# Moving an expert's row list behind the first tile, and unread products between four transposes

## The chip, the cores and the metric

One core of a Trainium2 chip runs the kernel. The metric is the device time of one execution in microseconds, lower is better; several executions are timed and their median is quoted. The profiled execution is one more, and carries the trace. TensorE is PE in the profile (PEld are its weight loads), VectorE is DVE, ScalarE is ACT, GpSimd is POOL.

## The reference, cut to what matters

A linear-attention layer with two layer norms over 4096 tokens of 256 features is followed by a mixture of eight experts. The stretch at issue lies where the second part begins.

```
Sm = softmax(xf @ Wr + br)                 # 4096 x 8
G_t, idx_t = top_k(Sm.T, k)                # each expert takes its 512 best tokens
tokens = xf[idx]                           # gather of rows
mid = silu(tokens @ Wu + bu)               # 256 -> 682, weights shared by two experts
out = mid @ W_down + b_down                # 682 -> 256
y = zeros.at[idx].add(G * out)             # scatter with add
x = layernorm(x + y)
```

## The kernel before, in words

Each engine has its own program, written out in order, and engines meet on semaphores. Nothing reorders the instructions of one engine; the order in the source is the order of execution.

The choice of the 512 tokens is made for the experts in two halves of four. The first half is searched before anything else; its thresholds, and each token's place, are known when `choose(0, ...)` on DVE ends. The second half is searched by ten rounds on the side: `guess(r)` on DVE compares the probabilities with seven candidates, `count_second(r)` on PE adds the counts over partitions in one product of seven columns, and `settle(r)` on DVE turns them into the next threshold. The second half is needed only from expert 2 on.

For each expert e of the first half the row list is made so: `spread(e)` on DVE writes one-hot tiles (four instructions, of which the last writes 128x4096 elements into `hot`, shown as `ht_all` in the trace), `lists(e)` on PE multiplies 32 of them with `pay`, and `numbers(e)` on DVE turns the product into `idx`. POOL's `gather(e)` then fetches 4 x 128 rows of `table` into `xg` with four indirect DMAs. `turn(e)` on PE transposes the rows (eight transposes, two for each of the four gathered tiles), ACT copies them to `xgt`, and `expert(e)` on PE runs the up products: six tiles f, of which the first five have two products of 512 columns each, and the last a few narrow ones. A product of 512 columns in f32 is recorded as two MATMUL rows, called passes here; a transpose is one. Then follow `lists(e + 2)`, `turn(e + 1)` and the down products.

`warm(count, width)` issues products of `ident` and `wup_s` into PSUM bank 5, which nobody reads. They stand in PE's order like any other product; `BLK` is 512, so `warm(1, BLK // 2)` is one of 256 columns. Ahead of the first expert PE's order before the change is `lists(0)`, five warm products, `lists(1)`, `turn(0)`, `count_second(0)`, half a warm product, and then expert 0. For expert 0, `turn(0)` waits for each gathered tile k on a semaphore of its own, `s_first[k]`.

Behind this stretch the experts follow one another on PE. From expert 4's last products on, their results are added to `ysum` by POOL, read back, normalised and written out.

Of the kernel before, what the change touches and what calls it, by code (L numbers as in the profile page):

```python
# [42 lines left out]
BLK = TB * P  # L43
# [11 lines left out]
KT = KSEL // P  # L55
# [79 lines left out]
def build(nc, x, xt, xtq, wqkv, bq, bv, wp, wpn, cols, rows, wr, wup, bup, wdn, cst, steps, out):  # L135
    with ExitStack() as ctx:
# [480 lines left out]
        def _(pe):  # L617
# [150 lines left out]
            def warm(count, width):  # L768

                for _ in range(count):  # L770
                    pe.matmul(ps[:, 5, 0:width], ident, wup_s[:, 0, 0:width], start=True, stop=True)
# [13 lines left out]
            def count_second(r):  # L785

                pe.wait_ge(s_cnt2, r + 1)
                pe.matmul(ps[:, 7, 0:CAND2], same[:], cnt2[:], start=True, stop=True).then_inc(s_tot2, 1)
# [6 lines left out]
            def lists(e):  # L795


                if e:
                    pe.wait_ge(s_hot, e + FIRSTS)
                for s in range(NT):  # L800
                    if e == 0 and s % (NT // FIRSTS) == 0:
                        pe.wait_ge(s_hot, s // (NT // FIRSTS) + 1)
                    mm = pe.matmul(ps[:, 6, 0:2 * KT], hot[:, :, s], pay[:, s].rearrange("p w k -> p (w k)"),  # L803
                                   start=(s == 0), stop=(s == NT - 1))
                mm.then_inc(s_idmm, 1)

            def turn(e):

                if e:

                    pe.wait_ge(s_gat[e % 2], 16 * KT * (e // 2 + e % 2))
                for k in range(KT):
                    if e == 0:
                        if k == KT // 2:
                            warm(1, BLK // 2)
                        pe.wait_ge(s_first[k], 16)
                    for c in range(C):
                        mm = pe.transpose(ps[:, 2 + c, k * P:(k + 1) * P], xg[:, e % 2, k, c * P:(c + 1) * P], ident)
                mm.then_inc(s_xtmm, 1)

            def expert(e):
                last = e == E - 1
                pe.wait_ge(s_xt, C * e + C)
                if e % GS == 0:
                    pe.wait_ge(s_wup, 16 * (e // GS) + 16)
                for f in range(FT):

                    pe.wait_ge(s_mid, e * FT + (f + 1))
                    for c in range(C):
                        if f < FT - 1:  # L830
                            mm = pe.matmul(ps[:, f % 2, :], wups[e // GS % 2][:, c, f * P:(f + 1) * P], xgt[:, c, :],  # L831
                                           start=(c == 0), stop=(c == C - 1))
                        else:
                            for side in range(2):
                                at = side * SIDE
                                mm = pe.matmul(ps[at:at + FR, f % 2, 0:HALVES].rearrange("p (a k) -> p a k", a=2),
                                               wups[e // GS % 2][:, c, f * P:F],
                                               xgt[:, c, :].rearrange("p (a b k) -> p b a k", a=2, b=2)[:, side],
                                               start=(c == 0), stop=(c == C - 1), tile_position=(0, at))
                    mm.then_inc(s_umm, 1)  # L840
                    if e == 0 and f == 1:
                        count_second(1)
                    if e < 2 and f in (3, FT - 1):
                        count_second(2 + 4 * e + f // 4)
                    if e == 2 and f == 1:
                        totals_of(1)
                    if e == 2 and f == 3:
                        places_of(1)
                if e + 2 < E and e != 2:
                    lists(e + 2)  # L850
                if not last:
                    if e:

                        pe.wait_ge(s_y, e * KT + 2)
                    turn(e + 1)
                pe.wait_ge(s_wdn, 48 * e + 48)
                for pair in range(KT // 2):
                    for j in (2 * pair, 2 * pair + 1):
                        if e:

                            pe.wait_ge(s_y, (e - 1) * KT + (j + 3))
                        if pair and not last:

                            pe.wait_ge(s_xt, C * (e + 2))
                        for f in range(FT - 1):
                            if j == 0:
                                pe.wait_ge(s_mid, e * FT + (f + 3))
                            pe.matmul(ps[:, down_bank(e, j), 0:D], mid[:, f, j * P:(j + 1) * P], wdns[e % 2][:, f, :],  # L868
                                      start=(f == 0), stop=False)
                    if pair == 0:  # L870
                        pe.wait_ge(s_mid, e * FT + (FT + 2))
                    for side in range(2):
                        at = slice(side * SIDE, side * SIDE + FR + 1)
                        pe.matmul(ps[:, down_bank(e, 2 * pair + side), 0:D], mid[at, FT - 1, pair * P:(pair + 1) * P], wdns[e % 2][at, FT - 1, :],  # L874
                                  start=False, stop=True, tile_position=(side * SIDE, 0)).then_inc(s_dmm, 1)
                    if e < 2:
                        count_second(4 + 4 * e + pair)
                    if e == 2 and pair == 0:
                        lists(4)
# [1 line left out]
            warm(2, BLK)  # L881
            warm(1, BLK // 2)
            lists(0)
            warm(5, BLK)
            lists(1)
            turn(0)
            count_second(0)
            warm(1, BLK // 2)

            pe.wait_ge(s_midone, 1)  # L890
            for e in range(E):
# [3 lines left out]
        def _(dve):  # L895
# [296 lines left out]
            def guess(r):  # L1192

                dve.wait_ge(s_thr2, r + 1)
                at = S_STEP2 + r * CAND2
                dve.tensor_tensor(cand2[:], thr2[:, 0:1].bitcast(I32).to_broadcast([P, CAND2]), stp[:, at:at + CAND2].bitcast(I32),
                                  ALU.bitwise_or).then_inc(s_cand2, 1)
                dve.wait_ge(s_cand2, r + 1)
                for q in range(CAND2):
                    last = dve.tensor_scalar(junk2[:, q, :], sv2[:], cand2[:, q:q + 1].bitcast(F32), 0.0, ALU.is_ge, ALU.add,  # L1200
                                             accum_out=cnt2[:, q:q + 1])
                last.then_inc(s_cnt2, 1)
# [34 lines left out]
            def gates(e):  # L1237
                if e == 0:
                    for j in range(KT):
                        dve.wait_ge(s_first[j], 16)  # L1240
                else:
                    dve.wait_ge(s_gat[e % 2], 16 * KT * (e // 2 + e % 2))
                dve.tensor_copy(gate[:, e, :].unsqueeze(2), xg[:, e % 2, :, D + e:D + e + 1]).then_inc(s_gate, 1)

            def expert(e):
                if e == 2:
                    dve.wait_ge(s_thr2, ROUNDS2 + 1)
                    choose(1, sv2[:], thr2[:, 0:1])
                    gates(e + 1)
                    spread(e + 2)  # L1250
                else:
                    if e:
                        spread(e + 2)
                    if e < 2:
                        for r in range(2 + 4 * e, 4 + 4 * e):
                            guess(r)
                            settle(r)
                    numbers(e + 2)
                    gates(e + 1)

                dve.wait_ge(s_ybfree, e + 2)
                for j in range(KT):
                    if e < 2 and j % 2 == 0:
                        guess(4 + 4 * e + j // 2)
                    dve.wait_ge(s_dmm, KT * e + (j + 1))
                    dve.tensor_scalar(yb[:, j, :], ps[:, down_bank(e, j), 0:D], gate[:, e, j:j + 1], None, ALU.mult).then_inc(s_y, 1)  # L1266
                    if e == 2 and j == 1:
                        numbers(e + 2)
                    if e < 2 and j % 2:
                        settle(4 + 4 * e + j // 2)  # L1270
# [5 lines left out]
            dve.wait_ge(s_svmm, 2)  # L1276
            dve.tensor_copy(sv2[:], ps[:, 7, 0:P]).then_inc(s_sv2, 1)
            dve.wait_ge(s_sv2, 1)
            spread(1)
            guess(0)  # L1280
            numbers(1)
            settle(0)
            gates(0)
            guess(1)
            spread(2)
            settle(1)
            for e in range(LATE):
                expert(e)

# [394 lines left out]
```

## Time and profile before

| | |
|---|---|
| median of 3 runs | 415.5 us (414.69 to 416.49) |
| profiled execution | 415.69 us, span of its instructions 413.9 us |
| PE busy | 354.0 us, 86% of the span |
| DVE busy | 236.3 us |
| POOL busy | 171.5 us |
| mean granted TensorE clock | 0.929 of full |
| chain that ended last | PE 56%, POOL 14%, DVE 14%, issue 7%, DMA 5% |

The span runs from the first to the last instruction; the time of an execution is 1.8 us more. A busy share is an average over stages with different limits, so the stretch around the change has to be read by itself. The granted clock has two levels here, 1.0 (2.4 GHz) and 0.5 (1.2 GHz); a value between them is a mean over a stretch.

### The profile page before, as it was taken

What the parts mean: (1) busy time and instruction counts of PE and PEld (TensorE: products, weight loads), DVE (VectorE), ACT (ScalarE), POOL (GpSimd) and SP (SyncE); (2) the same over time, 40 slices, a digit from 0 to 9 for tenths busy, and PEclk for the clock granted to TensorE, in tenths of its full rate; (3) what the DMA queues carried; (4) which work ended last, traced back from release to release, by engine and by line L of the source; (5) the groups of instructions that cost most, each with busy time, mean ns of one, the idle gap of its engine ahead of it and who ended that gap; (6) DMA issues with size and microseconds to landing.
All of it is one profiled execution on the core that took longest, in us unless ns stands there. A gap on an engine that the chain in (4) does not pass through costs nothing.

```text
span 413.9 us, 5760 instructions
## 1 busy us (share of the span) xinstructions
PE 354.0 (86%) x1699; PEld 243.4 (59%) x1699; DVE 236.3 (57%) x867; ACT 149.5 (36%) x358; POOL 171.5 (41%) x259
## 2 busy tenths in 40 slices
PE   8999999999998992115989999999999999999800
PEld 6878886666776661002636758485767667474600
DVE  0776567576788998887856475623040404946140
ACT  2333332345676895431023041312213040956000
POOL 0040025001458897000531363607445367577772
PEclk9999999999999997555969999999999999999965
DMA  8864634600033555990120273606544369966220
GB/s 253 266 224 145 209 116 141 225 17 2 26 105 128 170 183 185 35 127 16 37 68 2 56 133 108 118 6 146 128 102 59 90 98 354 346 194 214 91 86 36
DMA packets 50400, 52.17 MB, mean 126 GB/s; under 512 B 12305, under 2 KB 43202, under 8 KB 50370
## 3 DMA queue, kind: packets, MB, share of 16 engines
q1 hardware_dynamic: 44418, 40.67, 34.5%
q0 software_dynamic: 5952, 11.15, 12.3%
q8 instruction: 13, 0.21, 0.2%
q14 instruction: 17, 0.14, 0.2%
HBM read 33.84 MB, written 17.96 MB: 125 GB/s over the span
## 4 chain that ended last, share of the span: by engine, by line
PE 56%; POOL 14%; DVE 14%; issue 7%; DMA 5%; ACT 1%; POOLq 0%; DVEq 0%; SPq 0%; ACTq 0%
PE ps L831 11%; PE ps L868 11%; PE ps L634 7%; PE ps L658 6%; PE ps L650 5%; PE ps L803 3%; PE ps L731 3%; POOL heads L1589 2%; DVE qexp L1107 2%; POOL rstd L1515 2%; DMA heads<-ysum,idx 2%; PE ps L744 2%; DMA ysum<-yb,idx 2%; DVE heads L1297 2%; PE ps L874 2%
## 5 line engine op out<-in xcount | busy, mean ns | idle before, releaser
L1557 POOL DMA_INDIRECT xg<-table,idx x32 | 32.3, 1008 | 82.1 <-DVE idx L1234 47.6
L1446 ACT ACTIVATE ht_all<-ps,bup_s 128x512 f32<-128x512 f32 x40 | 27.4, 684 | 90.0 <-PE ps L831 90.0
L1564 POOL DMA_INDIRECT ysum<-yb,idx x20 | 34.3, 1715 | 29.2 <-DVE yb L1266 24.6
L831 PE MATMUL ps<-xgt,wup_s 128*128 128x512 f32 x80 | 37.8, 629 | 0.1
L868 PE MATMUL ps<-ht_all 128*128 128x256 f32 x160 | 36.3, 382 | 0.0
L868 PE MATMUL ps<-wdn_s,ht_all 128*128 128x256 f32 x160 | 36.2, 381 | 0.0
L831 PE MATMUL ps<-xgt,ht_all 128*128 128x512 f32 x80 | 35.9, 600 | 0.0
L634 PE MATMUL ps<-wqkv_s,heads 128*128 128x264 f32 x128 | 33.7, 412 | 0.7 <-DMA heads<-xt 0.7
L744 PE MATMUL ps<-wp_s,turned 128*128 128x264 f32 x128 | 33.7, 385 | 0.0
L868 PEld LDWEIGHTS ps<-ht_all 128*128 128x128 f32 x160 | 29.8, 190 | 5.1 <-issue 1.4
L868 PEld LDWEIGHTS ps<-wdn_s,ht_all 128*128 128x128 f32 x160 | 29.8, 190 | 4.4 <-issue 0.7
L1266 DVE TENSOR_SCALAR yb<-ps,gate 128x256 f32<-128x256 f32 x20 | 8.8, 479 | 38.9 <-PE ps L874 38.9
L650 PE MATMUL ps<-h_all,heads 128*128 128x258 f32 (+1 forms) x128 | 30.5, 382 | 0.5 <-DVE heads L943 0.4
L658 PE MATMUL ps<-ht_all,wqkv_s 128*128 128x512 f32 x64 | 30.2, 593 | 0.0
L634 PEld LDWEIGHTS ps<-wqkv_s,heads 128*128 128x128 f32 x128 | 26.1, 205 | 5.8 <-DMA wqkv_s<-wqkv 0.9
L831 PEld LDWEIGHTS ps<-xgt,wup_s 128*128 128x128 f32 x80 | 15.4, 200 | 19.6 <-issue 19.6
L650 PEld LDWEIGHTS ps<-h_all,heads 128*128 128x128 f32 x128 | 24.0, 190 | 5.0 <-issue 0.9
L831 PEld LDWEIGHTS ps<-xgt,ht_all 128*128 128x128 f32 x80 | 14.6, 190 | 18.0 <-issue 15.6
L1507 POOL TENSOR_TENSOR ve<-mv,cs 128x2 f32<-128x2 f32 (+1 forms) x34 | 9.3, 272 | 37.8 <-ACT z L1394 32.9
L1370 ACT ACTIVATE heads<-heads 128x512 f32<-128x512 f32 x16 | 10.1, 630 | 38.9 <-DVE heads L935 38.9
L1515 POOL TENSOR_TENSOR rstd<-ve,cs 128x2 f32<-128x2 f32 (+1 forms) x34 | 23.8, 700 | 0.2
L744 PEld LDWEIGHTS ps<-wp_s,turned 128*128 128x128 f32 x128 | 22.0, 191 | 2.3
(205 smaller groups left out, 667.8 us busy)
## 6 DMA issues: line engine op xcount, KB each, us to landing
h_all<-x SPq DMA_DIRECT2D x8, 512.0 KB, 5.3
ht_all<-xtq SPq DMA_DIRECT2D x8, 512.0 KB, 3.7
table<-x SPq DMA_DIRECT2D x32, 128.0 KB, 1.7
ysum<-x SPq DMA_DIRECT2D x32, 128.0 KB, 1.8
h_all<-ysum SPq DMA_DIRECT2D x8, 512.0 KB, 8.9
out<-h_all SPq DMA_DIRECT2D x8, 512.0 KB, 4.1
heads<-xt SPq DMA_DIRECT2D x7, 512.0 KB, 3.9
wdn_s<-wdn SPq DMA_DIRECT2D x4, 640.0 KB
```

Source lines behind the costliest of these rows:

```text
L634: mm = pe.matmul(ps[:, bank + u, 0:D + E], ht_ring[:, j // 2, c, at:at + P], wqkv_s[:, c, D:W_V], start=(c == 0), stop=(c == C - 1))
L650: mm = pe.matmul(ps[:, 2 + c, 0:HC], key[:, back % 4, u, c * P:(c + 1) * P], h_all[:, bass.ds(i * 8 + (2 * back + u), 1), :].rearrange("p ...
L658: mm = pe.matmul(ps[:, m, :], wqkv_s[:, c, m * P:(m + 1) * P], ht_all[:, c, bass.ds(n * BLK, BLK)], start=(c == 0), stop=(c == C - 1))
L731: mm = pe.matmul(ps[:, 2 + t % 2, c * (P + HH):(c + 1) * (P + HH)], qt[:, c, t * P:(t + 1) * P], kvk[:, c, :], start=True, stop=True)
L744: mm = pe.matmul(bank, turned[:, (t - 1) % TB, c, :], wp_s[:, c, :], start=False, stop=(c == C - 1))
L803: mm = pe.matmul(ps[:, 6, 0:2 * KT], hot[:, :, s], pay[:, s].rearrange("p w k -> p (w k)"), start=(s == 0), stop=(s == NT - 1))
L831: mm = pe.matmul(ps[:, f % 2, :], wups[e // GS % 2][:, c, f * P:(f + 1) * P], xgt[:, c, :], start=(c == 0), stop=(c == C - 1))
L868: pe.matmul(ps[:, down_bank(e, j), 0:D], mid[:, f, j * P:(j + 1) * P], wdns[e % 2][:, f, :], start=(f == 0), stop=False)
L1446: act.activation(mid[:, f, :], ps[:, f % 2, :], ACT.Silu, bias=bup_s[:, e // GS, f:f + 1]).then_inc(s_mid, 1)
L1515: pool.tensor_tensor(rstd[:, tile, first:last], ve[:, t, first:last], cs[:, C_HALF:C_HALF + last - first], ALU.pow).then_inc(s_rs, 1)
L1557: pool.indirect_dma_start(out=xg[:, e % 2, j, :], out_offset=None, in_=table[:, :], in_offset=bass.IndirectOffsetOnAxis(ap=idx[:, e, j:j + ...
L1564: pool.indirect_dma_start(out=ysum[:, :], out_offset=bass.IndirectOffsetOnAxis(ap=idx[:, e, j:j + 1], axis=0), in_=yb[:, j, :], in_offset= ...
```

## The change

On PE, `lists(1)` moves from its place between `lists(0)` and `turn(0)` to a place inside expert 0, behind its first up tile (f = 0). `count_second(0)` moves from behind `turn(0)` to ahead of it, and `count_second(1)` from inside expert 0 to ahead of it. `turn(0)` gets one and a half warm products ahead of each of its tiles 1, 2 and 3 (before: half a product ahead of tile 2). The warm products around it become six, three, one and two of full width, in place of five and a half one. On DVE, `guess(0)`, `settle(0)` and `guess(1)` move ahead of `spread(1)`; `settle(1)`, `gates(0)` and `guess(2)` come next, and only then `numbers(1)` and `spread(2)`. Round 2's `guess` is taken out of expert 0 accordingly.

```
-                        if k == KT // 2:
+                        if k:
+                            warm(1, BLK)
                             warm(1, BLK // 2)
                         pe.wait_ge(s_first[k], 16)
...
-                    if e == 0 and f == 1:
-                        count_second(1)
+                    if e == 0 and f == 0:
+                        lists(1)
...
             lists(0)
-            warm(5, BLK)
-            lists(1)
+            warm(6, BLK)
+            count_second(0)
+            warm(3, BLK)
             turn(0)
-            count_second(0)
-            warm(1, BLK // 2)
+            warm(1, BLK)
+            count_second(1)
+            warm(2, BLK)
...
                         for r in range(2 + 4 * e, 4 + 4 * e):
-                            guess(r)
+                            if r > 2:
+                                guess(r)
                             settle(r)
...
+            guess(0)
+            settle(0)
+            guess(1)
             spread(1)
-            guess(0)
+            settle(1)
+            gates(0)
+            guess(2)
             numbers(1)
-            settle(0)
-            gates(0)
-            guess(1)
             spread(2)
-            settle(1)
```

PE's order before, from the end of `lists(0)` to the third up tile of expert 0 (the line numbers are those of the source: 803 is `lists`, 771 `warm`, 818 a transpose of `turn`, 788 `count_second`, 831 an up product; a row may stand for several products of one kind):

```order
196 L771 MATMUL ps<-wup_s,cs 128x512 x5
197 L803 MATMUL ps<-pay,ht_all 128x8 x32
198 L818 MATMUL ps<-cs,xg 128x128 x4
199 L771 MATMUL ps<-wup_s,cs 128x256
200 L818 MATMUL ps<-cs,xg 128x128 x4
201 L788 MATMUL ps<-cnt,same 128x7
202 L771 MATMUL ps<-wup_s,cs 128x256
203 L831 MATMUL ps<-xgt,wup_s 128x512 x4
```

PE's order of the changed kernel over the same place, where 819 and 832 are the lines of the transposes and up products; the group of rows 200 to 202 comes twice more, up to row 208:

```order
196 L771 MATMUL ps<-wup_s,cs 128x512 x6
197 L788 MATMUL ps<-cnt,same 128x7
198 L771 MATMUL ps<-wup_s,cs 128x512 x3
199 L819 MATMUL ps<-cs,xg 128x128 x2
200 L771 MATMUL ps<-wup_s,cs 128x512
201 L771 MATMUL ps<-wup_s,cs 128x256
202 L819 MATMUL ps<-cs,xg 128x128 x2
...
209 L771 MATMUL ps<-wup_s,cs 128x512
210 L788 MATMUL ps<-cnt,same 128x7
211 L771 MATMUL ps<-wup_s,cs 128x512 x2
212 L832 MATMUL ps<-xgt,wup_s 128x512 x2
213 L803 MATMUL ps<-pay,ht_all 128x8 x32
```

Ahead of the first up product stood five wide and two half-wide warm products and the 32 products of `lists(1)`; now fifteen wide and three half-wide ones stand there, and `lists(1)` comes behind the first two up products.

DVE's order of the changed kernel from the start of the second search to the one-hot tiles of expert 2 (1199 and 1203 are `guess`, 1210 and 1213 `settle`, 1220 to 1229 `spread`, 1246 `gates`, 1235 and 1237 `numbers`; the words in brackets are the semaphores waited on):

```order
420 L1199 TENSOR_TENSOR cand<-thr,stp 128x7 [waits s_thr2,s_sv2]
...
423 L1210 SCALAR_TENSOR_TENSOR thr<-ps,cand 128x7 [waits s_tot2]
...
431 L1229 TENSOR_TENSOR ht_all<-part_f,iotas 128x4096
432 L1210 SCALAR_TENSOR_TENSOR thr<-ps,cand 128x7 [waits s_tot2]
433 L1213 TENSOR_REDUCE thr<-thr 128x1 [waits s_kept2]
434 L1246 COPY gate<-xg 128x4 [waits s_first2,s_first3,s_first1,s_first0]
435 L1199 TENSOR_TENSOR cand<-thr,stp 128x7 [waits s_thr2]
...
439 L1237 SCALAR_TENSOR_TENSOR idx<-idp 128x4 [waits s_idp]
...
443 L1229 TENSOR_TENSOR ht_all<-part_f,iotas 128x4096
444 L1210 SCALAR_TENSOR_TENSOR thr<-ps,cand 128x7 [waits s_tot2]
```

In the kernel before, `spread(1)` came first, then `guess(0)` and `numbers(1)`, and `settle(0)` only behind them. What moved is the first of the two wide one-hot instructions, which now stands behind a wait for `count_second(0)`, and `idx` of expert 1, which now stands behind a wait for `count_second(1)` and for the gathered rows.

## Rows read from the trace of the kernel before

**Rows 1.** The page: span, granted clock in tenths in 40 slices

```profile
span 413.9 us, 5760 instructions
...
PEclk9999999999999997555969999999999999999965
```

**Rows 2.** Busy time by stretch, then granted clock, DMA share and GB/s

```profile
199.90:208.00 8.10, 7.76 (x52) 4.65 (x51) 5.88 (x24) 0.00 (x0) 6.07 (x5) 1.00 0.22 58
208.60:214.90 6.30, 5.87 (x10) 2.82 (x11) 5.12 (x22) 1.40 (x3) 2.80 (x3) 0.50 0.32 86
...
222.93:327.00 104.07, 104.07 (x562) 70.30 (x560) 40.16 (x172) 23.84 (x40) 46.69 (x36) 1.00 0.42 89
```

**Rows 3.** PE's waits from 199.8 to 374 us: total, times, longest

```profile
PE ps L818 <- DMA xg<-table,idx: 1.2, 2, 0.8
```

**Rows 4.** PE in order of time from the end of `lists(0)`: start, us

```profile
199.88 4.54 PE L771 MATMUL ps<-wup_s,cs 128*128 128x512 f32 x10
...
204.25 2.03 PE L803 MATMUL ps<-pay,ht_all 128*128 128x8 bf16 x32
...
208.89 0.69 PE L818 MATMUL ps<-cs,xg 128*128 128x128 f32 x2 [0.84 <-DMA xg<-table,idx]
209.37 0.21 PE L788 MATMUL ps<-cnt,same 128*128 128x7 bf16 x1
209.44 1.20 PE L771 MATMUL ps<-wup_s,cs 128*128 128x256 f32 x2
210.79 5.80 PE L831 MATMUL ps<-xgt,wup_s 128*128 128x512 f32 x8
```

**Rows 5.** PE at the end of expert 0's up products

```profile
222.93 2.13 PE L803 MATMUL ps<-pay,ht_all 128*128 128x8 bf16 x32
224.92 1.07 PE L818 MATMUL ps<-cs,xg 128*128 128x128 f32 x8
225.83 0.38 PE L868 MATMUL ps<-wdn_s,ht_all 128*128 128x256 f32 x1
```

**Rows 6.** PE over the up products of expert 1

```profile
236.08 7.11 PE L831 MATMUL ps<-xgt,wup_s 128*128 128x512 f32 x16
...
245.99 2.02 PE L803 MATMUL ps<-pay,ht_all 128*128 128x8 bf16 x32
```

**Rows 7.** ACT's copies of the first transposed rows

```profile
209.62 1.07 ACT L1441 COPY xgt<-ps 128x512 f32<-128x512 f32 x2 [19.71 <-PE ps L818]
```

**Rows 8.** POOL's gathers in order of time, and their landing

```profile
200.72 1.31 POOL L1557 DMA_INDIRECT xg<-table,idx  x1 [36.91 <-DVE idx L1234]
202.34 2.17 POOL L1557 DMA_INDIRECT xg<-table,idx  x1 [0.30 <-issue]
...
206.06 0.95 POOL L1557 DMA_INDIRECT xg<-table,idx  x1 [0.30 <-issue]
...
226.24 0.95 POOL L1557 DMA_INDIRECT xg<-table,idx  x1 [14.23 <-PE ps L818]
...
DMA to landing us min/median/max: 2.7/2.8/4.0
```

**Rows 9.** DVE in order of time: `spread(1)`, `guess(1)`, `spread(2)`, `idx`

```profile
201.38 2.29 DVE L1226 TENSOR_TENSOR ht_all<-part_f,iotas 128x4096 bf16<-128x4096 bf16 x1
...
210.11 0.16 DVE L1196 TENSOR_TENSOR cand<-thr,stp 128x7 int32<-128x7 int32 x1
...
212.18 0.29 DVE L1217 TENSOR_TENSOR eq<-four_f,cs 128x128 f32<-128x128 f32 x1
...
212.90 2.28 DVE L1226 TENSOR_TENSOR ht_all<-part_f,iotas 128x4096 bf16<-128x4096 bf16 x1
...
225.30 0.16 DVE L1234 SCALAR_TENSOR_TENSOR idx<-idp 128x4 int32<-128x4 f32 x1
```

**Rows 10.** The chain that ended last, from expert 4's products on

```profile
322.52 4.51 PE ps L868 x20
327.72 0.87 DVE yb L1266 x2
```

## The prediction

> **What bounds the kernel now.** I read the page first: the span is 413.9 us, and the granted clock is at 9 tenths or more in nearly all of the 40 slices [rows 1]. One of the exceptions, the slice from 207 to 217 us at 6 tenths, is where the change lies. The busy times by stretch say what kind of stage follows: from 222.93 to 327 us PE is busy for 104.07 of 104.07 us at the full clock, while DVE is busy for 40 and POOL for 47 [rows 2]. From there to the tail PE alone sets the pace. The list of waits agrees: from 199.8 to 374 us PE waited for another engine's work 1.2 us in all, for the gathered rows of expert 0 [rows 3]. The chain that ended last runs over PE's down products up to expert 4's and then goes over to DVE's `yb` [rows 10], and what comes behind starts from those results. So whatever the stretch before 222.93 us gains or loses shifts all that follows by the same amount; I see no slack that could swallow it.
>
> PE's own order in the stretch [rows 4]: from 199.88 us ten warm passes, at 204.25 `lists(1)`, then transposes that wait for gathered rows (0.84 us for the last of them), the count, half a warm product, and at 210.79 the first up product. The clock was 1.00 from 199.9 to 208 us and 0.50 from 208.6 to 214.9 us [rows 2]: it fell while PE waited and transposed, and the first eight up passes took 5.80 us [rows 4]. The reader is to see two losses here, the waits and the slow passes, and how small they are beside what the change puts in.
>
> **The change part by part.** I walk PE's order from 199.88 us, at the full clock.
>
> Unit prices. A pass of 512 columns: ten from 199.88 to 204.25 are 4.37 us, 0.437 each [rows 4], so a wide warm product, two passes, is 0.87 and a half-wide one 0.44. Eight transposes and the start of the next work: 224.92 to 225.83 [rows 5], 0.91. `lists`: 222.93 to 224.92, 1.99 [rows 5]. A count: 209.37 to 209.44 even at the low clock [rows 4], I take 0.05. The up products of an expert with two counts inside, all at the full clock: 236.08 to 245.99 [rows 6], 9.91 us.
>
> 1. Six warm products, count, three more: 9 x 0.874 + 0.05 = 7.92, to 207.80 us. The count must not wait: `guess(0)` starts where `spread(1)` started, near 200.7 us, and one `guess` is 210.11 to 212.18, 2.07 us [rows 9], so it is done at about 202.8, and the count comes at 205.1.
> 2. `turn(0)`: 0.91 of transposes and 3 x 1.31 of warm products, 4.84, to 212.64. The gathered rows are no term. Before, the four issues began at 200.72, 202.34, once in between, and 206.06 [rows 8], and the second one took 2.17 in place of 0.95 beside DVE's wide one-hot instruction of 2.29 us [rows 8, 9]. That instruction now comes later, so the last issue begins at about 204.8, and lands 2.8 us on, at 207.6 [rows 8]; tile 3 is wanted at 212.4.
> 3. Warm, count, two warm: 3 x 0.874 + 0.05 = 2.67, to 215.31. ACT's copies run beside it: they began 0.2 after the last transpose's row would end at the full clock and took 1.07 [rows 7], so `xgt` is ready near 214.0 and is hidden. `guess(1)` can start when the count at 205.1 is settled, ends near 208, and its count at 213.5 finds it done. Expert 0 so begins at 215.31 and not at 210.79: **+4.5 us**.
> 4. Up products of expert 0: 9.91 and not 12.14 (210.79 to 222.93 [rows 4, 5]), since no wait breaks PE's stream and I expect the clock to stay at 1.00: **-2.2 us**. One count fewer stands in them, which is under 0.1.
> 5. `lists(1)` behind the first up tile: **+2.0 us**, no longer in item 1. It doesn't wait: `spread(1)` starts when `guess(1)` is done near 208 and needs 0.7 and 2.29 us, so `hot` is ready at 211, and the products come at 217.
>
> The sum: 4.5 - 2.2 + 2.0 = **+4.3 us** at the point that stood at 222.93. Another way to the same number: ten and a half wide products more, 9.2 us, against 5.0 us of waits and slow passes that go. The unread products are not hidden by anything, as PE is the engine that everything waits for, and the waits that they stand in were 1.2 us.
>
> The bounds of the unknown price, a warm product between two transposes: nothing at all if it only filled a wait, but the waits were 1.2 us in all [rows 3], so at least 3.9 - 1.2 us of the 3.9 there are new; and at the low clock up to 0.60 a pass of 256 columns (1.20 for two) [rows 4], twice the price. I take the full-clock one, as PE doesn't stop.
>
> DVE behind it: `numbers(1)` now waits for PE's `lists(1)`, done at 219.05. With the 0.54 us that `idx` needed behind `lists(2)` (224.92 to the end of the row at 225.30 [rows 5, 9]) the list of expert 1 is ready at 219.6, 13 us later than it was. `spread(2)` is queued behind it and ends 3.0 us on, at 222.6; it was ready at 215.2 [rows 9], and PE wants it at 227.2. The settling of round 2 stands behind it, for a count that PE issues at 224.3. Neither is late. POOL's four issues for expert 1 start between 0.3 and 0.8 us after `idx` (226.24 against 225.46 for the larger [rows 8, 9]), at 1.25 us each, so the last begins between 223.7 and 224.2, lands at 226.5 to 227.0, and with the 1.2 us of one stretched issue at up to 228.2. `turn(1)` wants the rows at 229.2. That leaves about 1 us of slack, the tightest spot of the change.
>
> The Trainium skill (SBUF: State Buffer, the section on who interferes with whom) says that the port pair that DVE and GpSimd share is an exclusive lock, and that a VectorE instruction with two SBUF inputs holds off a GpSimd one that reads SBUF until it is finished. The row of 2.17 us agrees in kind [rows 8]. By the rule the issue beside `spread(2)` could be held for all of 2.29 us, and the rows would land at up to 229.3; the sum would grow by 0.1 us.
>
> Result: 415.69 us of the profiled execution + 4.3 = 420.0. The median of the runs shown is 0.2 lower, 415.5, so I predict **419.8 us**.
>
> **The rivals.**
>
> *A: the clock falls anyway.* What brought it down at 208.6 us the rows don't settle: narrow list products, transposes and two short waits came just before it. If the narrow work did it rather than the waits, the clock may fall inside the changed `turn(0)` too, or behind `lists(1)` in expert 0. The price is that of before, 2.2 us or a little more, so 422 us. Against it: ahead of each transpose pair there are three wide passes, and the same 32 list products at 222.93 and 245.99 did not lower the clock [rows 2]. The Trainium skill (TensorE: Matmul & The Clock Gate, HAM oscillation) puts such falls down to waits between bursts of products. By that rule the changed order, which has none, keeps its clock; item 4 would stand as it is. 12%.
>
> *B: expert 1's rows are late.* A second stretched issue or a landing of 4.0 in place of 2.8 us [rows 8] eats the slack of 1 us and leaves 0.2 to 1.4 us of wait on PE ahead of `turn(1)`; 420 to 421.2 us. 12%.
>
> *C, on the other side: unread products that cost half.* If a warm product between work that is read took one pass's time, 0.44 us, the 10.5 added ones would be 4.6 us, below the 5.0 that goes, and the kernel would end near 415.2, not slower. It decides from 0.46 us a product down. Against it: ten warm passes in a row took 4.37 us, the price of the products that are read (7.11 us for sixteen, overlaps included [rows 6]). 3%.
>
> *D: the change is absorbed later.* If a stage behind 223 us waited for a transfer with a fixed date, part of the 4.3 us would be swallowed, and 417 would do. Against it: PE has no wait there and DMA is busy to 0.42 [rows 2, 3]. 4%.
>
> **How the numbers follow.** My forecast, PE's order at its own prices, has 69%, A 12, B 12, C 3, D 4. What a measurement of this kernel can tell from no change is about 0.5%, 2.1 us. The forecast, A and B lie beyond it on the slow side; C is within it; D may fall on either side of it. With a little for the scatter of the runs (0.9 us about their median) I give slower 0.93, same 0.05, faster 0.02. The range starts at 418.3, 1.5 below the forecast for prices a tenth too high and scatter, and ends at 422.3, where A lies.
>
> **What would show it.** The first up product near 215.3 us of the changed trace; a granted clock of 1.00 from 195 us on; four transpose pairs spaced by 1.3 us without a wait on DMA; `lists(1)` 1.75 us behind the first up product and 2.0 long; `lists(2)` at about 227.2; the rows of expert 1 landed by 228.2 and no wait in `turn(1)`; each later row of PE shifted by the same 4.3 us, and so the first `yb` of expert 4, from 327.7 to 332.0. I am wrong if the clock falls again, if the warm products are shorter than 0.87 us, or if the shift at 223 us is not the shift at the end.

## The result, and the profile after

The changed kernel took 420.6 us in the median of 4 runs (420.21 to 421.14), against 415.8 us for the kernel before (4 runs on the same chip). The medians are 4.8 us apart, and the ratio is 1.0128, with a 95% interval of 1.0098 to 1.0157: slower. In a later comparison, over 6 runs, the ratio was 1.0134 (1.0092 to 1.0176). The ratios here and below leave out executions more than 1.5% above the fastest of the same kernel, and differ by up to 0.2% from the ratio of the two medians.

The page of the changed kernel, to be laid beside [rows 1]:

```profile
span 418.4 us, 5805 instructions
...
PEclk9999999999999997556999999999999999999955
```

The slice from 207 to 217 us, at 6 tenths before, has no counterpart now: all slices from 199 us up to the last two are at 9. The low clock of the stretch is gone, and the span is 4.5 us longer all the same. PE's order in time shows why; start and duration in us, to be laid beside [rows 4, 5]:

```profile
199.49 5.40 PE L771 MATMUL ps<-wup_s,cs 128*128 128x512 f32 x12
204.72 0.17 PE L788 MATMUL ps<-cnt,same 128*128 128x7 bf16 x1
204.75 2.82 PE L771 MATMUL ps<-wup_s,cs 128*128 128x512 f32 x6
207.41 0.38 PE L819 MATMUL ps<-cs,xg 128*128 128x128 f32 x2
207.63 1.46 PE L771 MATMUL ps<-wup_s,cs 128*128 128x512 f32 x4
208.92 0.38 PE L819 MATMUL ps<-cs,xg 128*128 128x128 f32 x2
...
212.16 1.02 PE L771 MATMUL ps<-wup_s,cs 128*128 128x512 f32 x2
213.02 0.17 PE L788 MATMUL ps<-cnt,same 128*128 128x7 bf16 x1
213.05 1.96 PE L771 MATMUL ps<-wup_s,cs 128*128 128x512 f32 x4
214.85 1.88 PE L832 MATMUL ps<-xgt,wup_s 128*128 128x512 f32 x4
216.57 2.04 PE L803 MATMUL ps<-pay,ht_all 128*128 128x8 bf16 x32
218.47 5.40 PE L832 MATMUL ps<-xgt,wup_s 128*128 128x512 f32 x12
...
226.66 2.11 PE L803 MATMUL ps<-pay,ht_all 128*128 128x8 bf16 x32
```

Each row starts where the one above ends (the modelled ends overlap by 0.1 to 0.2 us), so PE never stops. I call the time from the first warm product behind `lists(0)` to the start of `lists(2)` *the stretch*. Before it took 23.05 us (199.88 to 222.93), now 27.17 (199.49 to 226.66): +4.1. The same in busy times, with the granted clock in the third column from the end:

```profile
199.50:214.85 15.35, 15.35 (x49) 7.65 (x48) 9.53 (x50) 1.07 (x2) 4.08 (x4) 1.00 0.13 36
214.85:226.66 11.81, 11.81 (x63) 6.02 (x62) 6.79 (x31) 3.44 (x5) 5.12 (x4) 1.00 0.17 47
```

The gathers of the changed kernel on POOL, for expert 0 and expert 1, to be laid beside [rows 8]:

```profile
200.33 1.22 POOL L1562 DMA_INDIRECT xg<-table,idx  x1 [36.96 <-DVE idx L1237]
201.85 0.97 POOL L1562 DMA_INDIRECT xg<-table,idx  x1 [0.30 <-issue]
203.13 0.94 POOL L1562 DMA_INDIRECT xg<-table,idx  x1 [0.30 <-issue]
204.38 0.95 POOL L1562 DMA_INDIRECT xg<-table,idx  x1 [0.30 <-issue]
219.28 0.95 POOL L1562 DMA_INDIRECT xg<-table,idx  x1 [13.95 <-DVE idx L1237]
220.53 2.29 POOL L1562 DMA_INDIRECT xg<-table,idx  x1 [0.30 <-issue]
```

The stretched issue went from the second gather of expert 0 to the second gather of expert 1, with the wide one-hot instruction. Where the chain leaves PE:

```profile
326.24 4.51 PE ps L869 x20
330.75 0.68 PE ps L875 x4
331.44 0.87 DVE yb L1270 x2
```

The first `yb` in the chain stood at 327.72 us [rows 10] and stands at 331.44: +3.7, which is the 4.1 of the stretch less 0.4 by which this execution came to the stretch earlier. The rest of the 4.5 of the span lies behind PE's part: from that `yb` to the end it was 86.2 us before and 87.0 after. The chain shows where the 0.8 us are. It waits there for the last of the four transfers that add expert 4's rows, from its issue on; first before, then after:

```profile
335.13 3.75 DMA ysum<-yb,idx
338.92 4.52 DMA ysum<-yb,idx
```

### The profile page after: what moved, and what is told of

Read it like the earlier page. It is cut to its first block, busy times and chain, and to the rows that moved or that the text cites. A ratio compares the mean times of both kernels' runs of the same rounds, so it can differ in the third digit from the quotient of the medians.

```text
span 418.4 us, 5805 instructions
## 1 busy us (share of the span) xinstructions
PE 359.7 (86%) x1721; PEld 246.2 (59%) x1721; DVE 236.8 (57%) x867; ACT 149.5 (36%) x358; POOL 172.3 (41%) x259
## 3 DMA queue, kind: packets, MB, share of 16 engines
q0 software_dynamic: 5952, 11.15, 11.9%
## 4 chain that ended last, share of the span: by engine, by line
PE 59%; DVE 13%; POOL 13%; issue 7%; DMA 5%; ACT 1%; POOLq 0%; DVEq 0%; SPq 0%; ACTq 0%
PE ps L832 11%; PE ps L869 10%; PE ps L634 7%; PE ps L658 6%; PE ps L650 5%; PE ps L771 5%; PE ps L803 3%; PE ps L731 3%; DVE qexp L1110 2%; POOL heads L1594 2%; POOL rstd L1520 2%; DMA heads<-ysum,idx 2%; DMA ysum<-yb,idx 2%; PE ps L744 2%; DVE heads L1302 2%
## 5 line engine op out<-in xcount | busy, mean ns | idle before, releaser
L832 PE MATMUL ps<-xgt,wup_s 128*128 128x512 f32 x80 | 35.7, 599 | 0.0
```

## The experiments

Twelve runs of nine kernels; the changed kernel and the kernel before are among them again. A difference is told by its lines; each median stands beside that of the kernel before on the same chip. *The stretch* is always the time defined above, read in one trace.

**1. Without the products between the transposes.**

```
                 for k in range(KT):
                     if e == 0:
-                        if k:
-                            warm(1, BLK)
-                            warm(1, BLK // 2)
                         pe.wait_ge(s_first[k], 16)
```

> The changed kernel without the unread products between the four transpose pairs (three of one and a half width, 3.93 us at the full clock); nothing else is different. Price theory (a product in PE's order costs its own time, 0.44 us a pass, and the clock stays up): first up product at 210.9 us of the trace instead of 214.85, clock 1.00, and about 416.7 us against 420.6 of the changed kernel. Clock theory (the products are what keeps the clock up): the clock falls to 0.50 behind the transposes as in the kernel before, the up products of expert 0 take 12.1 us instead of 9.9, and the time is near 418.9 us. Placement theory (the list inside expert 0 costs more than its own 2.0 us): above 417.5 us with the clock up and with expert 0's up products longer than 9.9 + 2.0 us.

416.87 us against 415.25, ratio 1.0026 (0.9993 to 1.006), so no difference from the kernel before is shown. The trace:

```profile
207.95 1.04 PE L816 MATMUL ps<-cs,xg 128*128 128x128 f32 x8
208.82 1.02 PE L771 MATMUL ps<-wup_s,cs 128*128 128x512 f32 x2
...
211.51 1.88 PE L829 MATMUL ps<-xgt,wup_s 128*128 128x512 f32 x4
```

The eight transposes run in one piece, nothing waits for rows, and the clock is 1.00 from 200 to 228 us. The stretch is 23.34 us, 3.83 less than the changed kernel's; the products were 3.93. They kept nothing up that needed them, and hid nothing.

**2. Twice the products**, `warm(2, ...)` for `warm(1, ...)` in both lines of the same place.

> The changed kernel with twice the unread products between the transposes: three wide and three half-wide more. Price theory: they cost what the first ones gave back when they went, 3.8 to 3.9 us: the stretch takes 31.1 us, and the median is 3.9 us above that of the changed kernel on the same chip. A rival, that products behind transposes are partly hidden by something: less than 3 us.

425.81 us against 415.5, ratio 1.0252 (1.0212 to 1.0292), and 4.4 above the changed kernel on that chip. The stretch is 30.95 us (196.84 to 227.79), 3.8 above the changed kernel's. None, one set, two sets: 23.3, 27.2, 31.0 us, so each set costs the same. The traced execution, 420.69 us, is the fastest of the six; the prices are read from the stretch, whose length doesn't hang on that.

**3. The changed kernel again.**

> The changed kernel once more, to see whether its full clock over expert 0's up products and its loss come again. Price theory: the stretch from the first warm product behind the first list to lists(2) takes 27.2 us again against 23.0 to 23.1 in three traces of the kernel before, clock 1.00, and 4 to 5 us are lost in the median of more runs (ratio 1.010 to 1.012). If the clock hangs on the execution here too, this trace may show 0.50 somewhere in the stretch and some 2 us more.

421.44 us against 415.5, ratio 1.0134 (1.0092 to 1.0176). The stretch is 27.23 us, at the full clock.

**4. A short cover**: the kernel of experiment 1, and

```
             warm(6, BLK)
             count_second(0)
-            warm(3, BLK)
+            warm(2, BLK)
             turn(0)
             warm(1, BLK)
             count_second(1)
-            warm(2, BLK)
+            warm(1, BLK // 2)
```

> The changed kernel without the products between the transposes, and with two in place of three ahead of turn(0) and a half in place of two behind count_second(1): 6.4 wide products less in all. Price theory: the transposes begin at 206.5 us, the last waits until the rows land at about 207.2, the first up product comes at 208.9, at the full clock, 6.0 us earlier than in the changed kernel: about 414.6 us, 1.2 faster than the kernel before. Clock theory: the clock falls, 2.2 us more, about 416.8 us, no faster than the kernel before.

415.0 us against 415.25, ratio 0.9978 (0.9949 to 1.0007). The stretch is as expected, 21.23 us, 1.8 shorter than in the kernel before, at the full clock. But little of it reaches the end. PE is busy without a wait from 225 to 340 us, and yet behind `lists(4)`, inside expert 2's down products:

```profile
268.89 4.48 PE L866 MATMUL ps<-wdn_s,ht_all 128*128 128x256 f32 x20
273.30 0.70 PE L872 MATMUL ps<-wdn_s,ht_all 43*128 43x256 f32 x4
273.93 2.13 PE L803 MATMUL ps<-pay,ht_all 128*128 128x8 bf16 x32
275.92 6.25 PE L866 MATMUL ps<-wdn_s,ht_all 128*128 128x256 f32 x20
```

and in the busy times:

```profile
277.00:278.00 1.00, 1.00 (x4) 0.50 0.00 0
278.00:279.00 1.00, 1.00 (x4) 0.50 0.04 8
279.00:280.00 1.00, 1.00 (x4) 0.50 0.45 127
280.00:281.00 1.00, 1.00 (x6) 0.92 0.53 135
```

Twenty passes that take 4.5 us otherwise took 6.25: the clock was at 0.50 in rows in which PE was busy throughout. It costs about 1.8 us.

**5. The short cover once more.**

> The short cover kernel once more on the same chip as the other one, to settle whether it beats the kernel before: its stretch was 1.8 us shorter in the trace, its median 0.9 us lower with an interval that touches no change. Price theory: 1.8 us less than the kernel before where no further clock fall comes, 0 where it comes behind lists(4); so a ratio of 0.995 to 0.999.

415.17 us against 415.6, ratio 1.0005 (0.9974 to 1.0035). The same slow passes behind `lists(4)`, 6.25 us from 275.67. A gain over the kernel before is not shown.

**6. The products added to the kernel before**, in place of its half product ahead of tile 2; lists and counts stay where they were.

> The kernel before, with the changed kernel's products between the transpose pairs in place of its half one, and nothing else. Price theory with the waits as cause of the fall: the transposes end at 211.0 us instead of 209.6, ACT's copies put the first up product at 212.3 instead of 210.79 (+1.5), the clock stays at 1.00 and the up products take 9.9 us instead of 12.1 (-2.2): 0.7 to 0.8 us faster than the kernel before, about 415.0 us. If the 32 narrow list products and not the waits bring the clock down: the clock falls all the same, the products cost up to 5 us, and the time is 417.5 us or more.

416.57 us against 415.25, ratio 1.0022 (0.9992 to 1.0053): neither number. The stretch is 24.16 us, 1.1 longer, and not 0.8 shorter. From `lists(1)` on the clock is 1.00 and the up products are fast, as expected. But the ten warm passes ahead of it took 6.07 us (198.46 to 204.53) in place of 4.37, since the clock fell at 198.7 us and stood at 0.50 until 202. That fall lies ahead of the first product that was added, right behind the 32 products of `lists(0)`, and PE had been busy without a break since 190.2 us. Without these 1.7 us the stretch would be 22.5, 0.6 shorter. Behind `lists(4)` the slow passes come too. As the clock had fallen and come back just before, this trace doesn't show by itself that the added products are what kept it up behind `lists(1)`.

**7 and 8. The move by itself**: the changed kernel's order with the warm products of the kernel before, in two kernels alike.

```
-                        if k:
-                            warm(1, BLK)
+                        if k == KT // 2:
                             warm(1, BLK // 2)
...
-            warm(6, BLK)
+            warm(5, BLK)
             count_second(0)
-            warm(3, BLK)
             turn(0)
-            warm(1, BLK)
+            warm(1, BLK // 2)
             count_second(1)
-            warm(2, BLK)
```

> The changed kernel's order of lists, counts and DVE work, with the kernel before's warm products (five, a half ahead of tile 2, a half behind): the move by itself. Price theory with no fall of the clock: PE idles until the rows land at about 207.2 us, the first up product comes near 208.8 us, expert 0's up products with the list inside take 11.9 us: about 414.5 us. Clock theory: PE waits for some 1.5 us inside the transposes, the clock falls, 2.2 us or more is added: 416.7 us or more, no faster than the kernel before.

> The list moved alone, with the warm products of the kernel before, profiled once more. In its first trace the clock stayed at 1.00 over four waits of 0.3 to 0.8 us and the stretch took 21.20 us, yet over 12 runs it was not faster than the kernel before. If the clock falls in some executions, this trace may show about 23 us in place of 21.2, with 0.50 over the first up products; if it never falls here, 21.2 again, and the lack of a gain lies elsewhere.

415.12 us against 415.25, ratio 1.0001 (0.9979 to 1.0023). The first trace:

```profile
206.52 0.44 PE L818 MATMUL ps<-cs,xg 128*128 128x128 f32 x2 [0.34 <-DMA xg<-table,idx]
206.80 0.60 PE L771 MATMUL ps<-wup_s,cs 128*128 128x256 f32 x2
207.84 0.44 PE L818 MATMUL ps<-cs,xg 128*128 128x128 f32 x2 [0.44 <-DMA xg<-table,idx]
209.06 0.44 PE L818 MATMUL ps<-cs,xg 128*128 128x128 f32 x2 [0.78 <-DMA xg<-table,idx]
...
210.70 1.96 PE L831 MATMUL ps<-xgt,wup_s 128*128 128x512 f32 x4 [0.77 <-issue]
```

and its clock:

```profile
201.40:210.70 9.30, 6.97 (x26) 3.33 (x26) 7.26 (x39) 1.07 (x2) 4.08 (x4) 1.00 0.22 59
210.70:222.56 11.86, 11.86 (x62) 6.08 (x63) 8.96 (x42) 3.45 (x5) 5.13 (x4) 1.00 0.18 47
```

Four gaps, 2.3 us in 9.3, and the clock doesn't fall (for the last of them the profile names no other engine). In the second trace it is the same: gaps of 0.37, 0.38, 0.85 and 0.77 us, clock 1.00, a stretch of 21.34 us against 21.20. So gaps of this size alone don't bring the clock down. What differs from the kernel before is that the 32 narrow products of `lists(1)` no longer stand right ahead of the transposes; the two counts, of one narrow product each, and DVE's order moved as well.

The stretch is 1.8 us shorter than before, and the median of 12 runs shows none of it. The clock falls elsewhere in both traces. The second has the slow passes behind `lists(4)` (6.25 us in place of 4.5). The first has none there, but the clock fell behind `lists(7)`, at 339.5 us, and in the first part of the program, in code that no experiment touches:

```profile
73.00:77.00 4.00, 4.00 (x10) 0.57 0.46 139
```

PE is busy for all of these 4 us; just ahead stand products of 128x32, 1x128 and 128x8. How much of the missing gain such falls explain is not shown.

**9 and 10. The kernel before, two more traces.**

> The kernel before, unchanged, profiled once more, to see whether its low clock in the first expert (0.50 from 208.6 to 214.9 us in the first trace) is there in each execution. If the waits of the stretch cause it, it comes again: from the first warm product behind the first list to the second expert-0 list (23.05 us in the first trace) about 23 us. If it hangs on where the execution stands when the stretch begins, it may be missing (about 21 us) or lie elsewhere.

> The kernel before, a third trace, for the same question: about 23 us for the same stretch if the waits cause the low clock each time, a value between 21 and 24 us that differs from the other traces if they don't.

The stretch took 23.09 and 22.99 us (23.05 in the first trace), each time with the low clock over the first up products:

```profile
210.75 5.86 PE L831 MATMUL ps<-xgt,wup_s 128*128 128x512 f32 x8
```

Three of three, and none has slow passes behind `lists(4)`. But three traces are not all executions. The mean granted clock is on record for 68 more executions of this kernel beside the experiments, leaving out one of 1991 us. In the three traces it is 0.928 to 0.929; in 35 of the 68 it is 0.926 or less, down to 0.915. Worked out over 415 us, 0.003 to 0.004 less is some 3 us more at 0.50, an estimate. So about half of the executions of the kernel before spent more time at the low level than its traces show.

**11. The list behind the third up tile.**

```
-                    if e == 0 and f == 0:
+                    if e == 0 and f == 2:
                         lists(1)
```

> The changed kernel with lists(1) behind the third up tile instead of the first; PE's work is the same. If the slack of expert 1's rows is what the traces say (last gather issued at 224.4, landed near 227.1, wanted at 228.6 us: 1.5 us), the 3.5 us of delay use it up: a wait on PE of about 2 us ahead of turn(1), part of it ahead of the last count of expert 0, since DVE's one-hot work is pushed in front of a search round; about 2 us slower than the changed kernel. If rows and counts have more slack than read, no change to the changed kernel.

426.65 us in a single run, 6 and not 2 above the changed kernel's median. The waits came as read:

```profile
228.14 0.18 PE L788 MATMUL ps<-cnt,same 128*128 128x7 bf16 x1 [1.26 <-DVE junk L1203]
228.18 2.12 PE L803 MATMUL ps<-pay,ht_all 128*128 128x8 bf16 x32
230.81 1.71 PE L819 MATMUL ps<-cs,xg 128*128 128x128 f32 x8 [0.51 <-DMA xg<-table,idx]
232.30 5.59 PE L869 MATMUL ps<-wdn_s,ht_all 128*128 128x256 f32 x20
```

1.3 us for the count and 0.7 for the rows (from the start of `lists(2)` to the transposes 2.63 us, 1.97 in the changed kernel; the bracket names 0.51 of it). Behind them the clock fell to 0.50: transposes 1.49 for 0.91 us, the down products up to the next rows 5.5 for 4.4. Behind `lists(4)` it fell again, 6.25 us. Waits 2.0, clock 3.4: 5.4 us, close to the 5.5 by which expert 4's results are later, counted from the start of the stretch. The gather's last issue began at 227.99 us and the transposes at 230.81, 2.8 later. By that landing the changed kernel's rows, issued at 224.37, were there at 227.2 and wanted at 228.6: it had 1.4 us of slack. The experiment so gives the size of this slack; for the time of the kernel it is one run.

**12. `lists(4)` moved away.** The short cover, with `lists(4)` behind the second pair of expert 2's down products and `numbers(4)` behind the fourth eviction.

> The short cover kernel with lists(4) behind the second pair of down products of expert 2 instead of between the two pairs, and numbers(4) behind DVE's fourth eviction of that expert. In three traces the clock fell to 0.50 for 3.4 us right behind lists(4), with no wait on PE, and the 20 down passes there took 6.25 in place of 4.48 us. Narrow-work theory (the clock is lost where narrow list and transpose products crowd together in an execution, not where PE waits): if the list gets away from the narrow one-hot and 43-row products around it, up to 1.8 us less than the short cover kernel in those executions, 0.5 to 1.5 us in the median. Rival: POOL's gather for expert 4 is pushed some 9 us back, the adding of rows behind it too, and DVE waits for the free buffer in expert 3: equal to or slower than the short cover kernel by up to 3 us.

415.65 us against 415.6, ratio 1.0007 (0.9976 to 1.0038), 0.5 above the short cover on the same chip. In its trace the clock stays at 1.00 from 195 to 340 us and the span is 412.1 us, the shortest of all, although the clock was at 0.50 from 71 to 74 us with PE busy, ahead of everything that was changed. But the median doesn't follow. The mean granted clock of its 12 executions goes from 0.927 to 0.935, against 0.934 in the trace, so the low clock doesn't stay away in each of them. Where it came is not on record, and whether moving `lists(4)` helps is open.

## Why the prediction came out as it did

**What bounds.** PE's order did decide. What was added to PE between 199 and 223 us stood behind it whole: the stretch grew by 4.1 us and the chain's `yb` came 3.7 later.

**Items 1 to 3, the first up product.** From the first warm product to it, 15.43 us were worked out and 15.36 measured; the transposes with their products 4.75 for 4.84. No transpose waited for a gather. Experiments 1 and 2 show the price by itself: 3.8 us for each 4.5 wide products, 0.85 a product. The last of the added products covered nothing: ACT's copies ended at 213.43 us, 1.4 us ahead of the first up product.

**Item 4, the clock given back.** The size held: up products and list 11.81 us where 11.9 were worked out. That the clock came back was right, but the reason that I leaned on is not borne out, so on this step the hit is partly luck. I had the stream without waits as what keeps the clock up. In experiments 7 and 8 PE stood idle four times and the clock stayed up in the stretch; in experiments 4, 5, 6 and 8 it fell behind `lists(4)`, where PE had not waited since 225 us. The Trainium skill (TensorE: Matmul & The Clock Gate, HAM oscillation) ties such falls to waits between bursts. Experiment 11 fits, where 2.0 us of waits, 0.5 us of them in front of the transposes, came just before the fall. The slow passes in the middle of a fully busy stretch don't, and the measurements decide. Counting the places named above, the clock fell nine times with PE fully busy, in seven traces: five times behind `lists(4)`, once each behind `lists(0)` and `lists(7)`, and twice in the first part (experiments 7 and 12), behind products of 128x32, 1x128 and 128x8. So narrow products stand just ahead of each fall, in the kernel before too. But the same work stood there in traces without a fall, and no kernel changed that work and nothing else, so the cause stays open.

**Item 5, the list inside expert 0.** 1.90 us for 2.0, and it waited for nothing.

**The slack of expert 1's rows.** Put at about 1 us, 1.4 by experiment 11's landing.

**Rival A** (the clock falls anyway) didn't come: 1.00 from 197 to 340 us in both traces of the changed kernel. The sign itself, 1.00 from 195 us on, was missed in the first of them, where the low clock of the search ahead of the stretch lasted until 196.5 us. That cost nothing: in the kernel before PE waited 0.69 us for DVE at that place, and the stretch began 0.4 us later there. In the relatives of the changed kernel the clock does fall, but some 55 us later, behind `lists(4)`: in five of the eight traces with a new order or added products in which that list kept its place (experiments 4, 5, 6, 8 and 11, but not 1, 2 and 7). I had looked for it in the first expert only. **Rival B** (late rows) needed 1.4 us more and came when experiment 11 added 3.5. **Rival C** (cheap products) falls with experiments 1 and 2. **Rival D** (absorbed later) falls with the shift of `yb`.

**The size.** 419.8 us were forecast and 420.6 measured, +4.3 against +4.8, and +5.9 in the medians of the second comparison. The stretch gives 4.1 to 4.2. What lies above comes behind it: from the last `yb` rows of expert 4 to the end the traces vary from 86.2 to 88.0 us, among kernels with the same code there (87.0 and 88.0 in the two traces of the changed kernel, 86.2, 86.4 and 86.7 in the three of the kernel before). The prediction had everything behind the stretch shift by one amount. In the changed kernel one transfer broke that: the last add of expert 4's rows took 4.52 and 5.58 us from its issue in its two traces, against 3.75 and 3.77 in two of the kernel before, where the chain runs over it. These 0.8 and 1.8 us make up its longer tail. It was long in experiment 11 as well (5.11) and not in experiment 2 (3.95), so a late expert 4 alone doesn't make it so; what does was not tested.

The rest of the scatter goes in part with the clock. In experiment 1 the five executions with a mean granted clock of 0.936 or 0.937 took 415.2 us on average, and the four with 0.930 or 0.931 took 417.1. A difference of one or two us between medians so needs the clock of each execution beside it.

## What to carry to other kernels

Unread products cost their full time when they stand on the engine that everything waits for. What they may earn is bounded by the waits and slow passes in the trace, and here 9.2 us were put in against 5.0. Before any are added, the low-clock stretch should be seen in more than one trace, and what stands just ahead of it tried in another place: the move of the list alone shortened the stretch by 1.8 us, as much as the best kernel with added products. And a gain in one stretch has to be followed to the end, since the clock can take it back elsewhere: for neither kernel was the whole time shown to be shorter than before.

## What the runs showed of the hardware that was not expected

The granted clock fell to 0.50 where PE was busy all the time. Behind `lists(4)` 20 passes that take 4.5 us then took 6.25, in five traces; with the other places it was nine falls in seven of the fourteen traces.

A POOL issue that begins while DVE's wide one-hot instruction runs ends 0.8 us behind it: DVE ended at 203.67 us and the issue at 204.51 [rows 8, 9]; in the changed kernel 222.00 and 222.82, in experiment 11 225.62 and 226.44. The delay was up to 1.35 us (2.29 against 0.94). The Trainium skill (SBUF — State Buffer, Who interferes with whom) calls the ports that the two engines share an exclusive lock, and says that a DVE instruction with two SBUF inputs contends for them with a GpSimd instruction that reads SBUF. These three issues agree with that. An issue that begins first is not held: in the changed kernel the one at 219.28 us took its 0.95 us, though the wide instruction began at 219.72, and that one took its usual 2.28 us too.
